# A mean-free second norm, tanh in place of lambda in the scan's drive, and the first norm's epsilon and negation on VectorE

## The chip, the cores and the metric

The kernel runs on one core of one Trainium2 chip. The metric is device microseconds for one execution, the median of several runs. The engines are TensorE (PE in the profile; its weight loads are PEld), VectorE (DVE), ScalarE (ACT), GpSimd (POOL) and SyncE (SP), which issues all DMAs here.

## What is computed

Tokens are 8 sequences of 256 rows of 128 features. A gated recurrence and a binarised feed-forward block, each followed by a layer norm without weights:

```python
h = x * rsqrt(mean(x * x) + 1e-5) * w_norm
u, z = split(h @ W_in.T);  u = silu(u)
lam = sigmoid(u @ W_dt.T + b_dt)
s_t = lam_t * s_{t-1} + (1 - lam_t) * u_t          # along each sequence of 256
x1 = layernorm(x + (x + (s * silu(z)) @ W_out.T))
bw = mean(abs(w), axis=1, keepdims=True) * sign(w) # for w1 and w2
x2 = layernorm(x1 + gelu(x1 @ bw1.T + b1) @ bw2.T + b2)
```

The layer norm is (x - mean) / sqrt(var + 1e-5) over the 128 features.

## The kernel before

The 2048 tokens are taken in four groups g = 0 to 3 of 512 (two sequences, or J = 4 tiles of 128 rows). In the first half of a group's work features lie on the partitions, in C = 2 chunks of 128 x 512; for the norms and the output rows lie on the partitions, in tiles of 128 x 128. Every engine's order is written out by hand, with semaphores between engines, so an instruction that waits holds everything behind it on its engine.

For each chunk ScalarE takes tanh of half the gate product from PSUM into lam (L369, through `gates`), and turns it into lam = 0.5 + 0.5 tanh in place (`lambdas`, L387 on ScalarE, L767 on VectorE for one chunk). VectorE makes the drive s = (lam - 1) u (L798), scans each of the two sequences of 256 in an instruction of its own (L807), and multiplies by silu(z) for both chunks at once (`gate_out`, L816, 128 x 1024). TensorE projects that out (L613). `residual1` on VectorE adds 2x (L830) and takes bn_stats (L821) and bn_aggr (L824) of each tile.

GpSimd's `inverse_deviation1(g)` then has up to four instructions: the negated mean (L299, where ScalarE normalises), variance plus epsilon (L291), power -0.5 (L294), and their product, the shift (L307). ScalarE's `layernorm1` (L412) or VectorE's (L839) makes x1 from these. TensorE transposes x1 (`turn_x1`, L626); ScalarE and VectorE make its high and low part (L426, L846); `ffn_in` (L635, L637), gelu on ScalarE (L369) and `ffn_out` (L647) follow. VectorE's `residual2` adds x1 + b2 (L860), takes the same statistics, GpSimd does the same steps for `inverse_deviation2`, and `layernorm2` (L439 on ScalarE, L873 on VectorE) makes the output. The last group is cut into pieces of 2, 1 and 1 tiles, and the last two have their epsilon added on VectorE (L866).

The scales of w2 are spread over partitions by one product of a matrix of ones with a diagonal of row sums (`spread_scales`, L657); `binarise_w2` (L899) multiplies the signs of the transposed w2 by them. VectorE's queue around this is: x1_lo(0), drive(2,1), drive(3,0), scan(2,1), layernorm1(1,0), gate_out(2), binarise_w2, scan(3,0), x1_lo(1), residual1(2), drive(3,1), add_b2(0), scan(3,1), gate_out(3). TensorE's is: turn_x1(1), spread_scales, ffn_in(0,2), project_out(2), ffn_in(0,3), ffn_in(1, 0 to 2), ffn_out(0), ffn_in(1,3), turn_x1(2).

Of the kernel before, what the change touches and what calls it, by code (L numbers as in the profile page):

```python
# [11 lines left out]
P = 128  # L12
# [4 lines left out]
def gated_scan_then_binary_ffn(nc, x, w_norm, W_inT, W_dtT, b_dt, W_outT, w1, w1T, b1, w2, w2T, b2, out):  # L17
# [52 lines left out]
    eps_by_vector = {(G - 1, 1), (G - 1, 2)}  # L70
# [9 lines left out]
    def half_of(hT, half):  # L80

        return hT[:, half * JH * P:(half + 1) * JH * P]

    with ExitStack() as ctx:
# [6 lines left out]
        def sem(name):  # L91
# [21 lines left out]
        w2T_sb = sb("w2T_sb", [P, HC, D])  # L113
        sign2 = sb("sign2", [P, HC, D])
        w2_sb = sb("w2_sb", [P, H])
        sum2 = sb("sum2", [P, 1])
        diag2 = sb("diag2", [P, D])
        bw2T = sb("bw2T", [P, HC, D])
        b2_sb = sb("b2_sb", [P, D])
        ident = sb("ident", [P, P])  # L120
        ones = sb("ones", [P, P])
# [13 lines left out]
        z = sb("z", [P, G, C, GT])  # L135
        lam = sb("lam", [P, 2, C, GT])
# [4 lines left out]
        stats2 = sb("stats2", [P, G, J, 6])  # L141
# [11 lines left out]
        mv2 = sb("mv2", [P, G, J, 2])  # L153
        vare2 = sb("vare2", [P, G, J])
        rstd2 = sb("rstd2", [P, G, J])
        minus_m2 = sb("minus_m2", [P, G, J])
        shift2 = sb("shift2", [P, G, J])
# [13 lines left out]
        w1_in, w1T_in, b1_in, w2_in, w2T_in, b2_in = (  # L171
            sem(n) for n in ("w1_in", "w1T_in", "b1_in", "w2_in", "w2T_in", "b2_in"))
# [3 lines left out]
        ones_ready = sem("ones_ready")  # L176
# [19 lines left out]
        ulo_ready = sem("ulo_ready")  # L196
        drive_ready = sem("drive_ready")
# [5 lines left out]
        stats2_done = sem("stats2_done")  # L203
        var1_ready = sem("var1_ready")
        vare_ready = sem("vare_ready")
        vare2_ready = sem("vare2_ready")
# [11 lines left out]
        diag2_ready = sem("diag2_ready")  # L218
# [3 lines left out]
        minus_m_ready = sem("minus_m_ready")  # L222
        shift2_ready = sem("shift2_ready")
# [10 lines left out]
        def _(sp):  # L234
# [14 lines left out]
            sp.dma_start(w2T_sb[:], w2T.rearrange("(c p) d -> p c d", p=P)).then_inc(w2T_in, 16)  # L249
# [3 lines left out]
            sp.dma_start(w2_sb[:], w2).then_inc(w2_in, 16)  # L253
# [10 lines left out]
        def _(pool):  # L264
# [6 lines left out]
            nc.gpsimd.memset(ones[:], 1.0).then_inc(ones_ready, 1)  # L271
            pool.wait_ge(power_ready, 1)

# [14 lines left out]
            def inverse_root(dst, mid, var, ready):  # L288

                nonlocal roots  # L290
                nc.gpsimd.tensor_scalar(mid, var, LN_EPS, None, ALU.add).then_inc(vare_ready, 1)  # L291
                roots += 1
                pool.wait_ge(vare_ready, roots)
                nc.gpsimd.tensor_tensor(dst, mid, minus_half[:, 0:dst.shape[1]], ALU.pow).then_inc(ready, 1)  # L294

            roots = 0

            def negate(dst, mean):
                nc.gpsimd.tensor_scalar(dst, mean, -1.0, None, ALU.mult).then_inc(minus_m_ready, 1)  # L299

            def shift(dst, minus_m, rstd, rstd_ready, n, ready):

                nonlocal shifts
                shifts += 1
                pool.wait_ge(minus_m_ready, shifts)
                pool.wait_ge(rstd_ready, n)
                nc.gpsimd.tensor_tensor(dst, minus_m, rstd, ALU.mult).then_inc(ready, 1)  # L307

            def inverse_deviation1(g):
                pool.wait_ge(var1_ready, J * (g + 1))  # L310
                if g in by_scalar1:
                    negate(minus_m1[:, g], mv1[:, g, :, 0])
                inverse_root(rstd1[:, g], vare1[:, g], mv1[:, g, :, 1], rstd1_ready)
                if g in by_scalar1:
                    shift(shift1[:, g], minus_m1[:, g], rstd1[:, g], rstd1_ready, g + 1, shift1_ready)

            def inverse_deviation2(g, i):
                a, b = PIECES[g][i]
                pool.wait_ge(var2_ready, J * g + b)
                if (g, i) in by_scalar:  # L320
                    negate(minus_m2[:, g, a:b], mv2[:, g, a:b, 0])
                if (g, i) in eps_by_vector:
                    pool.wait_ge(vare2_ready, 1 + sorted(eps_by_vector).index((g, i)))
                    nc.gpsimd.tensor_tensor(rstd2[:, g, a:b], vare2[:, g, a:b], minus_half[:, a:b],
                                            ALU.pow).then_inc(rstd2_ready, 1)
                else:
                    inverse_root(rstd2[:, g, a:b], vare2[:, g, a:b], mv2[:, g, a:b, 1], rstd2_ready)
                if (g, i) in by_scalar:
                    shift(shift2[:, g, a:b], minus_m2[:, g, a:b], rstd2[:, g, a:b], rstd2_ready,
                          pieces_before[g] + i + 1, shift2_ready)  # L330

            shifts = 0
# [19 lines left out]
        def _(act):  # L352
# [23 lines left out]
            def gates(g, *chunks):  # L376

                for c in chunks:
                    if g >= 2:
                        act.wait_ge(scan_done, B * (C * (g - 2) + c + 1))  # L380
                    take(("l", g, c), lam[:, g % 2, c], ACT.Tanh, scale=0.5, bias=half_bdt[:, c:c + 1])

            def lambdas(g, *chunks):

                for c in chunks:
                    act.wait_ge(chunk_taken, nth["l", g, c] + 1)
                    nc.scalar.activation(lam[:, g % 2, c], lam[:, g % 2, c], ACT.Copy, bias=0.5,  # L387
                                         scale=0.5).then_inc(lam_ready[g][c], 1)
# [45 lines left out]
            def layernorm2(g, i):  # L434

                act.wait_ge(shift2_ready, 1 + sorted(by_scalar).index((g, i)))
                a, b = PIECES[g][i]
                for j in range(a, b):
                    last = nc.scalar.activation(y[:, g, j], v2[:, g, j], ACT.Identity,  # L439
                                                scale=rstd2[:, g, j:j + 1], bias=shift2[:, g, j:j + 1])  # L440
# [40 lines left out]
            act.wait_ge(w2T_in, 16)  # L481
            nc.scalar.activation(sign2[:], w2T_sb[:], ACT.Sign).then_inc(sign2_ready, 1)
# [38 lines left out]
        def _(pe):  # L521
# [129 lines left out]
            def spread_scales():  # L651

                n = unit("a", 0)
                pe.wait_ge(ones_ready, 1)
                pe.wait_ge(diag2_ready, 1)
# [46 lines left out]
            spread_scales()  # L702
# [18 lines left out]
        def _(dve):  # L721
# [70 lines left out]
            def drive(g, *chunks):  # L792
# [221 lines left out]
```

## Time and profile before

| | us |
|---|---|
| median of 3 runs | 75.23 (74.57 to 75.31) |
| the profiled execution | 74.04 |
| span of the profiled execution, first to last instruction | 72.2 |
| busy: PE, DVE, ACT, POOL | 62.4, 56.6, 50.9, 23.7 |

The difference of 1.84 us between the profiled execution's time and its span lies before the first and after the last instruction. TensorE's granted clock was 0.998 over the span, which is its upper level of 2.4 GHz. All times below are in microseconds from the start of the span unless marked ns. An engine's instructions overlap a little at their ends, so the pitch from one start to the next is shorter than a duration.

### The profile page before, as it was taken

Reading aid. Unit: us, or ns where it says so; the run is one execution under the profiler, and the core shown is the slowest. Engines: PE = TensorE matmul, PEld = TensorE weight load, DVE = VectorE, ACT = ScalarE, POOL = GpSimd, SP = SyncE. Lnnn points to the kernel's source line nnn. Section 1 sums busy time; section 2 is a strip of 40 time slices with the busy share of each in tenths; the row PEclk is TensorE's granted clock in tenths of the full one; section 3 lists DMA queues with packets and bytes.
Section 4 is the critical chain, followed back from the end, with each engine's and each line's share of the span. In section 5 each row is a group of like instructions: output and inputs, shape, how many; then the busy total and the mean of one; then the engine's idle time right before and its main releaser. Section 6 shows DMA issues by size and latency. Waiting matters only on the chain.

```text
span 72.2 us, 1208 instructions
## 1 busy us (share of the span) xinstructions
PE 62.4 (86%) x370; PEld 51.4 (71%) x370; DVE 56.6 (78%) x170; ACT 50.9 (70%) x99; POOL 23.7 (33%) x46
## 2 busy tenths in 40 slices
PE   1999999999999999994999999946999999999000
PEld 1985874487458988963886989926989998998000
DVE  0348779999999999995599999993993469588950
ACT  6135789998979988469999999365499427973100
POOL 4080794000000006922600005835417002867530
PEclk9999999999999999999999999999999999999999
DMA  0869996000000000000000000000000300006322
GB/s 0 207 202 350 284 331 190 0 0 0 0 5 0 0 9 0 0 0 5 0 0 0 0 0 9 0 0 0 0 0 0 124 21 0 9 0 197 98 73 73
DMA packets 6886, 3.95 MB, mean 55 GB/s; under 512 B 736, under 2 KB 6496, under 8 KB 6880
## 3 DMA queue, kind: packets, MB, share of 16 engines
q1 hardware_dynamic: 6880, 3.87, 18.8%
q8 instruction: 3, 0.05, 0.3%
q14 instruction: 3, 0.02, 0.1%
HBM read 2.82 MB, written 1.05 MB: 54 GB/s over the span
## 4 chain that ended last, share of the span: by engine, by line
PE 52%; DVE 21%; POOL 10%; ACT 7%; issue 5%; POOLq 1%; DVEq 0%
PE rows L647 12%; PE wide L599 10%; PE wide L663 5%; DVE s L807 5%; PE wide L550 4%; DVE stats L821 4%; PE wide L556 4%; PE wide L551 4%; POOL rstd L294 4%; ACT x L412 3%; PE wide L635 3%; PE wide L637 3%; PE rows L613 2%; POOL minus_m L299 2%; DVE s L798 2%
## 5 line engine op out<-in xcount | busy, mean ns | idle before, releaser
L647 PEld LDWEIGHTS rows<-bw2T,hid 128*128 128x128 f32 x128 | 14.9, 192 | 0.3
L647 PE MATMUL rows<-bw2T,hid 128*128 128x128 f32 x128 | 15.0, 275 | 0.0
L299 POOL TENSOR_SCALAR minus_m<-mv 128x4 f32<-128x4 f32 (+1 forms) x6 | 2.6, 440 | 34.6 <-DVE mv L824 34.6
L369 ACT ACTIVATE hid<-wide,b_sb,alpha 128x512 f32<-128x512 f32 x16 | 11.5, 775 | 2.8 <-PE wide L637 2.8
L807 DVE TENSOR_TENSOR_SCAN s<-lam,s 128x256 f32<-128x256 f32 x16 | 10.1, 672 | 0.0
L294 POOL TENSOR_TENSOR rstd<-vare,minus_half 128x4 f32<-128x4 f32 (+1 forms) x9 | 8.9, 983 | 0.8
L550 PE MATMUL wide<-hT_hi,win_lo 128*128 128x512 f32 (+1 forms) x20 | 8.1, 417 | 0.0
L613 PEld LDWEIGHTS rows<-wout_sb,gated 128*128 128x128 f32 x64 | 7.6, 192 | 0.4 <-DVE gated L816 0.2
L613 PE MATMUL rows<-wout_sb,gated 128*128 128x128 f32 x64 | 7.8, 276 | 0.0
L821 DVE BATCH_NORM_STATS2 stats<-v 128x6 f32<-128x128 f32 x32 | 7.3, 283 | 0.4
L599 PE MATMUL wide<-u,wdt_sb 128*128 128x512 f32 x16 | 7.4, 597 | 0.1
L551 PE MATMUL wide<-hT_hi,win_hi 128*128 128x512 f32 (+1 forms) x20 | 6.8, 355 | 0.0
L412 ACT ACTIVATE x<-v,shift,rstd 128x128 f32<-128x128 f32 x10 | 4.3, 487 | 3.6 <-POOL shift L307 3.6
L635 PE MATMUL wide<-x1T_hi,sign 128*128 128x512 f32 x16 | 6.7, 422 | 0.0
L556 PE MATMUL wide<-hT_lo,win_hi 128*128 128x512 f32 x16 | 6.3, 406 | 0.0
L637 PE MATMUL wide<-x1T_lo,sign 128*128 128x512 f32 x16 | 6.3, 395 | 0.0
L846 DVE TENSOR_TENSOR x1T_lo<-turn,x1T_hi 128x512 fp32r<-128x512 f32 x4 | 2.7, 683 | 4.5 <-ACT x1T_hi L426 4.5
L285 POOL TENSOR_TENSOR rms_inv<-meansq,minus_half 128x4 f32<-128x4 f32 (+1 forms) x5 | 4.6, 923 | 4.6 <-DVE meansq L729 4.5
L369 ACT ACTIVATE lam<-wide,half_bdt 128x512 f32<-128x512 f32 x8 | 5.5, 682 | 0.7 <-PE wide L599 0.4
L798 DVE SCALAR_TENSOR_TENSOR s<-lam,u 128x512 f32<-128x512 f32 x8 | 5.3, 675 | 0.1
L439 ACT ACTIVATE y<-v,shift,rstd 128x128 f32<-128x128 f32 x10 | 4.2, 486 | 1.7 <-POOL shift L307 1.6
L729 DVE CUSTOM_DVE_ANT_0 square<-x_sb 128x128 f32<-128x128 f32 x12 | 2.8, 287 | 3.2 <-DMA x_sb<-in_x 3.2
(76 smaller groups left out, 122.2 us busy)
## 6 DMA issues: line engine op xcount, KB each, us to landing
x_sb<-in_x SPq DMA_DIRECT2D x3, 256.0 KB, 4.2
w_sb<-in_w SPq DMA_DIRECT2D x2, 256.0 KB, 5.2
out_y<-y SPq DMA_DIRECT2D x2, 256.0 KB, 2.3
out_y<-y SPq DMA_DIRECT2D x4, 128.0 KB, 1.8
x_sb<-in_x SPq DMA_DIRECT2D x2, 128.0 KB, 2.2
win_sb<-in_W_inT SPq DMA_DIRECT2D x1, 256.0 KB, 2.9
wdt_sb<-in_W_dtT SPq DMA_DIRECT2D x1, 256.0 KB, 4.4
w2T_sb<-in_w2T SPq DMA_DIRECT2D x1, 256.0 KB, 4.6
```

The source lines that it names most:

```text
L294: nc.gpsimd.tensor_tensor(dst, mid, minus_half[:, 0:dst.shape[1]], ALU.pow).then_inc(ready, 1)
L369: nc.scalar.activation(dst, wide[i % BANKS][:], func, **more).then_inc(chunk_taken, 1)
L550: nc.tensor.matmul(dst, win_lo[:, e:e + P], h, start=(half != 1), stop=False)
L551: nc.tensor.matmul(dst, win_hi[:, e:e + P], h, start=False, stop=False)
L556: nc.tensor.matmul(wide[nth[kind, g, c] % BANKS][:], win_hi[:, e:e + P], hT_lo[:, g % 2], start=False, stop=True).then_inc(chunk_ready, 1)
L599: last = nc.tensor.matmul(dst, wdt_sb[:, k, c * P:(c + 1) * P], u[:, g, k], start=(k == 0), stop=(k == C - 1))
L613: last = nc.tensor.matmul(rows[n % ROW_BANKS][:, j], gated[:, g % 2, k, j * P:(j + 1) * P], wout_sb[:, k], start=(k == 0), stop=(k == C - 1))
L635: nc.tensor.matmul(dst, w, x1T_hi[:, g % 2], start=True, stop=False)
L637: nc.tensor.matmul(dst, w, x1T_lo[:, g % 2], start=False, stop=True).then_inc(chunk_ready, 1)
L647: last = nc.tensor.matmul(rows[n % ROW_BANKS][:, j - a], hid[:, g % 2, c, j * P:(j + 1) * P], bw2T[:, c], start=(c == 0), stop=(c == HC - 1))
L807: nc.vector.tensor_tensor_scan(s[:, g % 2, c, at], lam[:, g % 2, c, at], s[:, g % 2, c, at], 0.0, ALU.mult, ALU.subtract).then_inc(scan_do ...
L821: nc.vector.bn_stats(stats[:, g, j], v[:, g, j]).then_inc(done, 1)
```

## The change

- The second norm becomes mean-free. x1 has no mean by its own norm, b2 is centred once on VectorE (`centre_b2`), and w2 is centred over its output features. For that the signs of the untransposed w2 are multiplied by (identity - 1/128) scaled by the row means of abs(w2): `centre_w2`, four 128 x 128 products instead of one, after which `binarise_w2` is a copy. The transposed w2 is no longer loaded.
- `residual2` takes one multiply-and-sum per tile (tensor_tensor_reduce, as L729 does in the first stage), with 1/128 and epsilon folded in. GpSimd has the power alone, and `layernorm2` is a product alone.
- In the first norm epsilon and the negated mean are two small VectorE instructions behind bn_aggr; GpSimd has power and product.
- tanh goes to a tile of its own, th. The drive is (th - 1) u, twice the old one, and `gate_out` carries the factor 0.5 in a scalar_tensor_tensor. The first column of each sequence in lam is zeroed once, so that one scan of 512 runs over both sequences, and `lambdas` writes the other 255 columns of each.

```diff
-            sp.dma_start(w2T_sb[:], w2T.rearrange("(c p) d -> p c d", p=P)).then_inc(w2T_in, 16)
+            sp.dma_start(w2_sb[:], w2).then_inc(w2_in, 16)
...
             def inverse_deviation1(g):
-                pool.wait_ge(var1_ready, J * (g + 1))
-                if g in by_scalar1:
-                    negate(minus_m1[:, g], mv1[:, g, :, 0])
-                inverse_root(rstd1[:, g], vare1[:, g], mv1[:, g, :, 1], rstd1_ready)
+                pool.wait_ge(vare1_ready, g + 1)
+                nc.gpsimd.tensor_tensor(rstd1[:, g], vare1[:, g], minus_half[:], ALU.pow).then_inc(rstd1_ready, 1)
...
-            def spread_scales():
+            def centre_w2():
...
-                nc.tensor.matmul(rows[n % ROW_BANKS][:, 0], ones[:], diag2[:], start=True,
-                                 stop=True).then_inc(rows_ready, 1)
+                for c in range(HC):
+                    last = nc.tensor.matmul(rows[n % ROW_BANKS][:, c], sign2[:, c * P:(c + 1) * P], spread2[:],
+                                            start=True, stop=True)
+                last.then_inc(rows_ready, 1)
...
             def scan(g, *chunks):
...
-                    for b in range(B):
-                        at = slice(b * SEQ, (b + 1) * SEQ)
-                        nc.vector.tensor_tensor_scan(s[:, g % 2, c, at], lam[:, g % 2, c, at], s[:, g % 2, c, at],
-                                                     0.0, ALU.mult, ALU.subtract).then_inc(scan_done, 1)
+                    nc.vector.tensor_tensor_scan(s[:, g % 2, c], lam[:, g % 2, c], s[:, g % 2, c],
+                                                 0.0, ALU.mult, ALU.subtract).then_inc(scan_done, 1)
...
+                dve.wait_ge(var1_ready, J * (g + 1))
+                nc.vector.tensor_scalar(vare1[:, g], mv1[:, g, :, 1], LN_EPS, None, ALU.add).then_inc(vare1_ready, 1)
+                if g in by_scalar1:
+                    nc.vector.tensor_scalar(minus_m1[:, g], mv1[:, g, :, 0], -1.0, None,
+                                            ALU.mult).then_inc(minus_m1_ready, 1)
...
             def residual2(g, i):
...
-                statistics(v2, stats2, stats2_done, mv2, g, range(a, b), var2_ready)
...
+                    nc.vector.tensor_tensor_reduce(square2[:, j % 2], v2[:, g, j], v2[:, g, j], 1.0 / D, LN_EPS,
+                                                   ALU.mult, ALU.add, vare2[:, g, j:j + 1]).then_inc(var2_ready, 1)
...
+            def centre_b2():
+
+                dve.wait_ge(b2_in, 16)
+                nc.vector.tensor_reduce(sum_b2[:], b2_sb[:], AX_X, ALU.add).then_inc(sum_b2_ready, 1)
...
             sums_of_w2()
+            centre_b2()
             lambdas(0, 0)
```

## Rows read from the trace of the kernel before

**Rows 1.** Windows: start and end, length, busy of each engine (instructions), PE clock, DMA.
```profile
49.40:66.70 17.30, 17.27 (x136) 16.37 (x136) 11.78 (x45) 11.16 (x21) 7.65 (x18) 1.00 0.12 36
66.70:72.20 5.50, 0.00 (x0) 0.00 (x0) 2.58 (x11) 0.32 (x1) 1.75 (x3) 0.98 0.27 83
```

**Rows 2.** Waits: engine and line, what it waited for, total us, times, longest us.
```profile
DVE x1T_lo L846 <- ACT x1T_hi L426: 4.5, 3, 1.6
...
ACT x L412 <- POOL shift L307: 3.6, 2, 1.9
...
PE turn L626 <- ACT x L412: 2.5, 2, 1.5
```

**Rows 3.** Timeline of POOL, first norm: start, us, engine, line, instruction, [idle before].
```profile
27.75 1.12 POOL L299 TENSOR_SCALAR minus_m<-mv 128x4 f32<-128x4 f32 x1 [16.11 <-DVE mv L824]
...
29.55 1.32 POOL L294 TENSOR_TENSOR rstd<-vare,minus_half 128x4 f32<-128x4 f32 x1
31.02 0.20 POOL L307 TENSOR_TENSOR shift<-minus_m,rstd 128x4 f32<-128x4 f32 x1
...
34.24 1.04 POOL L294 TENSOR_TENSOR rstd<-vare,minus_half 128x4 f32<-128x4 f32 x1
```

**Rows 4.** Timeline of DVE while POOL works for group 0.
```profile
27.58 1.19 DVE L816 TENSOR_TENSOR gated<-s,z 128x1024 f32<-128x1024 f32 x1
...
29.29 0.68 DVE L798 SCALAR_TENSOR_TENSOR s<-lam,u 128x512 f32<-128x512 f32 x1
```

**Rows 5.** Timeline of DVE and POOL around the first norm of group 2.
```profile
43.57 0.36 DVE L824 BATCH_NORM_AGGREGATE mv<-stats 128x2 f32<-128x6 f32 x4
...
45.02 1.26 DVE L807 TENSOR_TENSOR_SCAN s<-lam,s 128x256 f32<-128x256 f32 x2
45.27 1.26 POOL L294 TENSOR_TENSOR rstd<-vare,minus_half 128x4 f32<-128x4 f32 x1
...
46.68 0.92 POOL L307 TENSOR_TENSOR shift<-minus_m,rstd 128x4 f32<-128x4 f32 x1
```

**Rows 6.** Groups by line and shape: busy us, mean ns of one, idle before.
```profile
L807 DVE TENSOR_TENSOR_SCAN s<-lam,s 128x256 f32<-128x256 f32 x16 | 10.1, 672 | 0.0
...
L613 PE MATMUL rows<-wout_sb,gated 128*128 128x128 f32 x64 | 7.8, 276 | 0.0
```

**Rows 7.** Timeline of PE and DVE around spread_scales and binarise_w2.
```profile
39.20 0.39 PE L657 MATMUL rows<-diag,ones 128*128 128x128 f32 x2
...
39.71 0.68 DVE L899 SCALAR_TENSOR_TENSOR bw2T<-sign,rows 128x512 f32<-128x512 f32 x1
```

**Rows 8.** DMA issue of b2, its time to landing, and lambdas(0,0) on DVE.
```profile
8.56 0.43 SPq L255 DMA_DIRECT2D b_sb<-in_b  x1
...
b_sb<-in_b SPq DMA_DIRECT2D x1, 64.0 KB, 4.4
...
13.80 0.42 DVE L767 TENSOR_SCALAR lam<-lam 128x512 f32<-128x512 f32 x1
```

**Rows 9.** The end: timeline of PE, DVE and POOL, and the chain's last DVE row.
```profile
61.13 5.54 PE L647 MATMUL rows<-bw2T,hid 128*128 128x128 f32 x48
...
64.98 0.42 DVE L860 TENSOR_TENSOR v<-x1b,rows 128x256 f32<-128x256 f32 x1 [0.16 <-PE rows L647]
...
67.35 0.29 DVE L860 TENSOR_TENSOR v<-x1b,rows 128x128 f32<-128x128 f32 x1
...
68.52 0.66 POOL L324 TENSOR_TENSOR rstd<-vare,minus_half 128x1 f32<-128x1 f32 x1 [0.40 <-DVE vare L866]
...
69.21 0.35 DVE y L873
```

**Rows 10.** Timeline of the first stage: tensor_tensor_reduce on DVE beside a power on POOL.
```profile
9.59 1.08 POOL L285 TENSOR_TENSOR rms_inv<-meansq,minus_half 128x4 f32<-128x4 f32 x1
...
9.72 0.28 DVE L729 CUSTOM_DVE_ANT_0 square<-x_sb 128x128 f32<-128x128 f32 x1
...
9.93 0.28 DVE L729 CUSTOM_DVE_ANT_0 square<-x_sb 128x128 f32<-128x128 f32 x1
```

More of the change, by code:

```diff
@@ L112, in gated_scan_then_binary_ffn @@
         b1_sb = sb("b1_sb", [P, HC])
-        w2T_sb = sb("w2T_sb", [P, HC, D])
-        sign2 = sb("sign2", [P, HC, D])
         w2_sb = sb("w2_sb", [P, H])
+        sign2 = sb("sign2", [P, H])
         sum2 = sb("sum2", [P, 1])
-        diag2 = sb("diag2", [P, D])
+        centring = sb("centring", [P, D])
+        spread2 = sb("spread2", [P, D])
         bw2T = sb("bw2T", [P, HC, D])
         b2_sb = sb("b2_sb", [P, D])
+        sum_b2 = sb("sum_b2", [P, 1])
+        b2_centred = sb("b2_centred", [P, D])
         ident = sb("ident", [P, P])
-        ones = sb("ones", [P, P])
         minus_half = sb("minus_half", [P, J])
@@ L270, in _ @@
                                     pattern=[[-1, P]], channel_multiplier=1).then_inc(ident_ready, 1)
-            nc.gpsimd.memset(ones[:], 1.0).then_inc(ones_ready, 1)
+            pool.wait_ge(ident_ready, 1)
+            nc.gpsimd.tensor_scalar(centring[:], ident[:], 1.0, -1.0 / D, ALU.mult, ALU.add).then_inc(centring_ready, 1)
             pool.wait_ge(power_ready, 1)
+            nc.gpsimd.memset(lam[:].rearrange("p k c (b t) -> p (k c b) t", b=B)[:, :, 0], 0.0).then_inc(lam_zeroed, 1)
             def inverse_rms(g, a, b):
@@ L319, in inverse_deviation2 @@
                 pool.wait_ge(var2_ready, J * g + b)
[L320 to L332, printed above, removed]
+                nc.gpsimd.tensor_tensor(rstd2[:, g, a:b], vare2[:, g, a:b], minus_half[:, a:b],
+                                        ALU.pow).then_inc(rstd2_ready, 1)
             inverse_rms(0, 0, 2)
@@ L815, in gate_out @@
                     dve.wait_ge(rows_ready, unit("s", g - 2) + 1)
-                nc.vector.tensor_tensor(gated[:, g % 2], s[:, g % 2], z[:, g], ALU.mult).then_inc(gated_ready, 1)
-            def statistics(v, stats, done, mv, g, tiles, ready):
-                for j in tiles:
-                    nc.vector.bn_stats(stats[:, g, j], v[:, g, j]).then_inc(done, 1)
-                for j in tiles:
-                    dve.wait_ge(done, J * g + j + 1)
-                    nc.vector.bn_aggr(mv[:, g, j], stats[:, g, j]).then_inc(ready, 1)
+                nc.vector.scalar_tensor_tensor(out=gated[:, g % 2], in0=s[:, g % 2], scalar=0.5, in1=z[:, g],
+                                               op0=ALU.mult, op1=ALU.mult).then_inc(gated_ready, 1)
             def residual1(g):
@@ L832, in residual1 @@
                 dve.wait_ge(rows_taken, n + 1)
-                statistics(v1, stats1, stats1_done, mv1, g, range(J), var1_ready)
+                for j in range(J):
+                    nc.vector.bn_stats(stats1[:, g, j], v1[:, g, j]).then_inc(stats1_done, 1)
+                for j in range(J):
+                    dve.wait_ge(stats1_done, J * g + j + 1)
+                    nc.vector.bn_aggr(mv1[:, g, j], stats1[:, g, j]).then_inc(var1_ready, 1)
+                dve.wait_ge(var1_ready, J * (g + 1))
[3 more added lines that the diff above has]
+                                            ALU.mult).then_inc(minus_m1_ready, 1)
             def layernorm1(g, half):
@@ L862, in residual2 @@
                 dve.wait_ge(rows_taken, n + 1)
[L863 to L867 removed]
+                for j in range(a, b):
+                    if J * g + j >= 2:
+                        dve.wait_ge(var2_ready, J * g + j - 1)
+                    nc.vector.tensor_tensor_reduce(square2[:, j % 2], v2[:, g, j], v2[:, g, j], 1.0 / D, LN_EPS,
+                                                   ALU.mult, ALU.add, vare2[:, g, j:j + 1]).then_inc(var2_ready, 1)
             def layernorm2(g, i):
```

106 lines of the change are left out of this document (47 added, 59 removed).

## The prediction

> **What bounds the kernel now.** The waits come first. ScalarE waited 3.6 us in two stretches (1.9 and so 1.7) for GpSimd's shift, and TensorE 2.5 us in two stretches (1.5 and 1.0) for the x1 that ScalarE makes from it [rows 2]. These are the first norms of groups 0 and 2. Apart from them TensorE runs nearly without a break: from 49.4 to 66.7 it is busy 17.27 of 17.30 us [rows 1], at the upper clock. Then it is done, and 5.5 us follow in which it has nothing: the last statistics, power, product and store [rows 1]. So three things can be won: the two waits, 2.5 us at most, and part of the tail. TensorE's own work stands in the way of more.
>
> Next, what the waits are made of. For group 0 GpSimd starts the negated mean at 27.75 and ends the shift at 31.22 [rows 3]; for group 2 the last bn_aggr ends at 43.93 and the shift ends at 47.60 [rows 5]. The reader is to see that these instructions work on four columns and still take 1.12, 1.32 or 0.92 us. The power took 1.04 at 34.24 and 1.32 at 29.55 [rows 3]. The long ones lie beside VectorE instructions with two operands in SBUF: the negation began at 27.75 inside gate_out and ended 0.10 after it (27.58 + 1.19 = 28.77, and 28.87); the power of 29.55 began inside a drive that ends at 29.97 and ended 0.91 later [rows 3, 4]; the shift of 46.68 ended at 47.60 behind gate_out(3). So a GpSimd instruction that starts inside such a VectorE instruction waits for its end, and then gets in between two of them: the power behind the drive was let in although the next VectorE instruction followed at once. That decides what shorter GpSimd work is worth here.
>
> **VectorE ahead of the first norm.** centre_b2 adds a reduction and a product of 128 x 128. A 128 x 128 instruction has a pitch of 0.21 (9.72 to 9.93) [rows 10]; with a wait for its own result I estimate 0.5 us. The merged scans give some back: one of 256 takes 0.672 [rows 6] and a pair 1.26 [rows 5], so the second adds 0.588, 0.084 less than its own length. That bounds the fixed part that one start less can save: nothing, or 0.08. I take 0.06 for each of the four pairs ahead of residual1(0), so 1.20 for a scan of 512. lambdas(0,0) takes 0.42 for 512 columns [rows 8]; its new form of two rows of 255 is not in this trace. The nearest row is that one, so I take no change; the upper bound is the 0.68 of a 512-column instruction with two operands [rows 4], 0.26 more. VectorE then reaches the first norm 0.5 - 0.24 = 0.26 us later.
>
> By the Trainium skill, VectorE: DVE Perf Modes, section Mode 2×_2P, a single-source fp32 instruction keeps the doubled rate if the outermost dimension of both sides is even, which two rows of 255 meet; no row here shows that pattern. By it the 0.42 stays.
>
> **The shift of group 0.** From bn_aggr's end (27.67, 0.08 before the negation) to the shift's end it was 3.55. After: VectorE adds epsilon at once and starts gate_out(1) about 0.16 later; the power starts about 0.3 after bn_aggr, inside it, and is held to 0.16 + 1.19 = 1.35 [rows 4]. It ends 0.91 later, at 2.26, the product starts 0.14 on, at 2.40, inside the drive behind u_low (0.60 pitch, then 0.68: it ends at 2.55) and ends at 2.64. With 0.03 of latency this is 2.67. The gain is 0.88, less the 0.26: x1(0) comes 0.62 us earlier, within the 1.0 that TensorE waits. gate_out(1) itself ends at 29.31 instead of 28.77, which delays project_out(1) by some 0.2; TensorE still reaches turn_x1(0) before x1(0) is there. VectorE's two additions to residual1 (about 0.2 for each of groups 0 and 1) fit into the 1.6 that it waited for the high part of x1(0) [rows 2].
>
> **The centring products.** TensorE has four products instead of one ahead of ffn_in(0,2): 8 records against 2. Records of this shape follow each other at 0.112 (48 of them in 5.54, less 0.16 by which the last outlasts its pitch [rows 9]; one is 0.276 long [rows 6]), so that is 0.90 instead of 0.22. Before, they began at 39.20 and binarise_w2 at 39.71, when VectorE was free for it [rows 7]. After, they begin 0.62 earlier, at 38.58, and end at 38.58 + 0.90 + 0.16 for the last one's end = 39.64; binarise_w2 starts at 39.70, where VectorE, 0.62 and one merged scan ahead, would have been free at 39.03. So VectorE stalls 0.67, and what is queued behind binarise_w2 is scan(3,0), x1_lo(1) and residual1(2): the gain of group 0 is given back there. project_out(2), behind the same products, moves by 0.68 - 0.62, so hardly at all. One merged scan remains: residual1(2) comes 0.06 earlier. The copy in binarise_w2 reads 512 columns from PSUM as before (0.68 [rows 7]); I cost the swap at nothing, with VectorE's next wait as the only place where it could show.
>
> **The shift of group 2.** 43.93 to 47.60 was 3.67. After: drive(3,1) runs from 0.16 to 0.84 (0.68 [rows 4]) and holds the power; 0.84 + 0.91 = 1.75; the product starts at 1.89, inside scan(3,1), which now is one instruction of 1.2 from 1.37 to 2.57. Whether a scan holds GpSimd too is a bound on both sides. The power of 45.27 lay in two scans and took 1.26 instead of 1.04 [rows 3, 5], so I take that it does: 2.66, with latency 2.69, a gain of 0.98. If not, the product ends near 2.1, and 0.6 more is won. With the 0.06 TensorE gets x1(2) 1.04 us earlier; it would itself arrive 1.5 earlier than it started before, so a gap of 0.5 remains. From there to 66.7 its work is the same and unbroken [rows 1], so the 1.04 is kept to TensorE's end.
>
> **The tail.** Before, TensorE ended at 66.67 and the last product began at 69.21, 2.54 later: VectorE was still busy with the third-last piece, took v2 of the last at 67.35, and the power began at 68.52 [rows 9]. After, a tile needs one multiply-and-sum (0.28, and its sum read within 0.29 [rows 10]) instead of three instructions, and VectorE is free when TensorE ends: v2 0.09 behind it (as the 0.09 from 64.89 to 64.98, with 1.79 of TensorE's records left [rows 9]), 0.32 later the multiply-and-sum, 0.29, 0.13 to the power, 0.68 for it: 1.51, and I take 1.55. The gain is 1.0.
>
> The wider edits on ScalarE (a product instead of a product and a sum) and the load of w2T that is no longer made I cost at nothing: the first hides behind TensorE's unbroken work after 49.4 [rows 1], and no wait for that load is among the long ones.
>
> **Sum.** 1.04 + 1.0 = 2.04 us off the profiled execution's 74.04: 72.0. The median of the runs stood 1.19 above that execution, so 75.23 - 2.04 = 73.2.
>
> **The rivals.**
> *GpSimd holds VectorE in the tail.* Multiply-and-sum has two SBUF operands where bn_stats had one. If the power of piece (3,0), about 0.7 long, held the next tile's, each of the last two pieces would wait, and the tail's gain would fall from 1.0 to about 0.35: 73.85. Against it: the power that began at 9.59 did not delay the multiply-and-sums of 9.72 and 9.93, which kept their pitch of 0.21 [rows 10]. The Trainium skill, SBUF — State Buffer, section "SBUF: two separate sides", states this rule: whichever of the two starts first has the shared port pair for its whole instruction. By it the time would be 73.85; the trace agrees for VectorE first and not for GpSimd first.
> *The power starves.* If it does not get in between drive(3,1), add_b2(0) and the scan, it starts at 2.57, ends at 3.5, and the product lies under gate_out(3) until 3.85: no gain at group 2, and 75.23 - 1.0 = 74.2. Against it: the power of 29.55 got in between two.
> *The other side: b2 is late.* centre_b2 waits for b2 in the middle of VectorE's queue, where before it was waited for only ahead of add_b2(0). It was issued at 8.56 and took 4.4 [rows 8], so it landed near 12.96; VectorE gets there at 13.80. Issued one DMA earlier, it has a slack of 0.84 or more. Every microsecond past 13.80 goes to everything behind. The change decides to slower when it eats 2.04 us, from a landing at 15.8, 7.3 after its issue; over 1% slower from 16.6. Its own load took 4.4, so little speaks for it.
> *More is won.* The scan holds nothing: 73.2 - 0.6 = 72.6.
>
> **How the numbers follow.** Forecast 0.60; tail held 0.12; starved 0.10; more won 0.10; b2 late 0.04; something else 0.04. The range takes in the scan's two bounds and the slow lambdas(0,0) (73.5), the tail rival and the starved power, and a few tenths on the low side for VectorE's stall at binarise_w2: 72.2 to 74.2. A measurement of this kernel can tell about 1% from no change, so faster means below 74.48: forecast, tail, more won and half of the starved power, 0.87; same (the other half and the mild end of the last two) 0.08; slower 0.05.
>
> **What would show it.** In the new profile: the power of group 0 about 2 us long, ending 0.9 behind gate_out(1); a VectorE wait of 0.5 to 0.7 ahead of binarise_w2 for TensorE; a TensorE gap of some 0.5 ahead of turn_x1(2) and of a few tenths ahead of turn_x1(0); the last product about 1.55 behind TensorE's end. I am wrong if centre_b2 waits for a DMA, if TensorE has a gap after 50 us, or if a multiply-and-sum in the tail takes longer than 0.3 us beside a power.

## The result and the profile after

The changed kernel takes 71.15 us (median of 4 runs, 70.97 to 72.35) against 74.9 us before on the same chip: a ratio of 0.9511, 95% interval 0.9426 to 0.9596. Ratios here and below leave out the runs that lie over 1.5% above the fastest of their kernel. The median is 2.05 us under the forecast and below its range. Every wait that the prediction named became shorter, and TensorE after 49 us remained without a break.

The profiled execution of the changed kernel took 72.35, the longest of its runs, and most of the excess lies in its first 12 us. So its rows are used only for the late windows, and for the rest those of a second execution of the same kernel (71.30, run as e1 below).

Windows of the changed kernel, the answer to [rows 1] (start and end, length, busy of each engine, PE clock, DMA):

```profile
49.30:66.60 17.30, 17.26 (x136) 16.36 (x136) 12.37 (x57) 10.44 (x21) 5.72 (x7) 1.00 0.15 40
66.60:70.60 4.00, 0.00 (x0) 0.00 (x0) 1.46 (x7) 0.00 (x0) 1.10 (x3) 0.77 0.34 95
```

TensorE's last stretch is as long as before; the stretch behind it went from 5.50 to 4.00 us. Waits of the changed kernel, second execution (total us, times, longest), the answer to [rows 2]:

```profile
ACT x L386 <- POOL shift L298: 1.3, 2, 0.8
...
DVE bw2T L886 <- PE rows L631: 0.5, 1, 0.5
...
PE turn L599 <- ACT x L386: 0.4, 1, 0.4
```

ScalarE's wait for the shift fell from 3.6 to 1.3, TensorE's for x1 from 2.5 to 0.4, and VectorE has the new wait ahead of `binarise_w2`. GpSimd for groups 0 and 2 in that execution (start, us, engine, line, instruction, idle before), the answer to [rows 3, 5]:

```profile
28.24 1.98 POOL L294 TENSOR_TENSOR rstd<-vare,minus_half 128x4 f32<-128x4 f32 x1 [16.60 <-DVE vare L808]
30.36 0.25 POOL L298 TENSOR_TENSOR shift<-minus_m,rstd 128x4 f32<-128x4 f32 x1
...
44.10 1.45 POOL L294 TENSOR_TENSOR rstd<-vare,minus_half 128x4 f32<-128x4 f32 x1 [8.28 <-DVE vare L808]
45.70 0.72 POOL L298 TENSOR_TENSOR shift<-minus_m,rstd 128x4 f32<-128x4 f32 x1
```

VectorE beside it:

```profile
27.59 0.36 DVE L806 BATCH_NORM_AGGREGATE mv<-stats 128x2 f32<-128x6 f32 x4
...
28.14 1.22 DVE L792 SCALAR_TENSOR_TENSOR gated<-s,z 128x1024 f32<-128x1024 f32 x1
...
39.64 0.69 DVE L886 COPY bw2T<-rows 128x512 f32<-128x512 f32 x1 [0.51 <-PE rows L631]
...
43.46 0.36 DVE L806 BATCH_NORM_AGGREGATE mv<-stats 128x2 f32<-128x6 f32 x4
...
45.21 1.22 DVE L783 TENSOR_TENSOR_SCAN s<-lam,s 128x512 f32<-128x512 f32 x1
```

The power of group 0 ends at 30.22, 0.86 behind the end of `gate_out(1)` at 29.36, inside which it started; the product of group 2 ends at 46.42, with the merged scan (46.43). bn_aggr to shift takes 2.66 and 2.60, where 3.55 and 3.67 stood. The tail of that execution, the answer to [rows 9]; TensorE ended at 65.49:

```profile
65.59 0.29 DVE L839 TENSOR_TENSOR v<-x1b,rows 128x128 f32<-128x128 f32 x1 [0.27 <-PE rows L620]
65.91 0.29 DVE L845 CUSTOM_DVE_ANT_0 square<-v 128x128 f32<-128x128 f32 x1
...
66.29 0.55 POOL L303 TENSOR_TENSOR rstd<-vare,minus_half 128x1 f32<-128x1 f32 x1 [0.22 <-DVE vare L845]
...
66.88 0.29 DVE y L852
```

The executions differ by almost 2 us in the first stage, whatever the kernel, so places are compared from the start of `project_out(1)` on TensorE (its first record, 29.18 us in the trace of before). TensorE comes to it without a gap in every trace of the table, so it does not move with VectorE. All are differences of rows of the timelines; "tail" is TensorE's end to the start of the last product, "end" from there to the end of the span.

| | before | changed (e1) | second norm (e3) | first norm (e4) | drive (e5) | both norms (e10) | scan split (e6) | b2 later (e9) |
|---|---|---|---|---|---|---|---|---|
| bn_aggr of group 0 ends | -1.52 | -1.75 | -1.53 | -1.51 | -1.78 | -1.52 | -1.75 | -1.66 |
| bn_aggr to shift, group 0 | 3.56 | 2.66 | 3.55 | 2.66 | 4.08 | 2.66 | 2.67 | 2.66 |
| turn_x1(0) starts | 4.35 | 3.23 | 4.33 | 3.47 | 4.61 | 3.46 | 3.23 | 3.31 |
| bn_aggr to shift, group 2 | 3.67 | 2.60 | 3.67 | 2.07 | 3.63 | 2.08 | 2.08 | 2.08 |
| turn_x1(2) starts | 20.16 | 18.45 | 20.73 | 17.68 | 20.27 | 18.27 | 17.95 | 18.02 |
| TensorE ends | 37.49 | 35.79 | 38.07 | 35.11 | 37.61 | 35.62 | 35.29 | 35.36 |
| tail | 2.54 | 1.39 | 1.39 | 2.19 | 2.56 | 1.39 | 1.39 | 1.40 |
| end | 2.97 | 2.60 | 2.60 | 2.63 | 3.02 | 2.60 | 2.61 | 2.61 |
| median us | 74.5 | 71.28 | 73.34 | 71.03 | 74.22 | 70.94 | 70.66 | 70.42 |

In the first profiled execution of the changed kernel (72.35 us) the eight places read, from the top, -1.46, 2.67, 3.52, 2.60, 18.76, 36.10, 1.39 and 2.60.

### The profile page after: what moved, and what is told of

The parts are those of the page before. It is cut to its first block, busy times and chain, and to the rows that moved or that the text cites. A ratio compares the mean times of both kernels' runs of the same rounds, so it can differ in the third digit from the quotient of the medians.

```text
span 70.6 us, 1216 instructions
## 1 busy us (share of the span) xinstructions
PE 64.1 (91%) x376; PEld 53.4 (76%) x376; DVE 55.8 (79%) x169; ACT 50.0 (71%) x99; POOL 18.8 (27%) x29
## 3 DMA queue, kind: packets, MB, share of 16 engines
HBM read 2.56 MB, written 1.05 MB: 51 GB/s over the span
## 4 chain that ended last, share of the span: by engine, by line
PE 31%; DVE 21%; POOL 8%; issue 7%; ACT 4%; POOLq 1%; DVEq 0%
PE rows L620 13%; DVE s L783 5%; POOL rstd L294 5%; PE turn L599 3%; PE wide L608 3%; PE wide L610 3%; ACT x L386 3%; PE rows L586 3%; DVE stats L803 2%; DVE s L775 2%; DVE u_lo L760 2%; POOL rstd L303 2%; DVE v L799 2%; POOL shift L298 1%; DVE gated L792 1%
## 5 line engine op out<-in xcount | busy, mean ns | idle before, releaser
L294 POOL TENSOR_TENSOR rstd<-vare,minus_half 128x4 f32<-128x4 f32 x4 | 5.8, 1456 | 32.1 <-DVE vare L808 32.1
L783 DVE TENSOR_TENSOR_SCAN s<-lam,s 128x512 f32<-128x512 f32 x8 | 9.7, 1218 | 0.0
L523 PE MATMUL wide<-hT_hi,win_lo 128*128 128x512 f32 (+1 forms) x20 | 9.1, 457 | 0.0
L303 POOL TENSOR_TENSOR rstd<-vare,minus_half 128x2 f32<-128x2 f32 (+2 forms) x7 | 5.4, 786 | 11.1 <-DVE vare L845 11.1
L524 PE MATMUL wide<-hT_hi,win_hi 128*128 128x512 f32 (+1 forms) x20 | 7.9, 394 | 0.0
L341 ACT ACTIVATE th<-wide,half_bdt 128x512 f32<-128x512 f32 x8 | 5.5, 688 | 0.6 <-PE wide L572 0.4
L523 PEld LDWEIGHTS wide<-hT_hi,win_lo 128*128 128x128 f32 x20 | 4.8, 242 | 1.2 <-issue 0.6
L524 PEld LDWEIGHTS wide<-hT_hi,win_hi 128*128 128x128 f32 x20 | 4.8, 240 | 0.9 <-issue 0.5
L775 DVE SCALAR_TENSOR_TENSOR s<-th,u 128x512 f32<-128x512 f32 x8 | 5.3, 679 | 0.0
L341 ACT ACTIVATE u<-wide 128x512 f32<-128x512 f32 x8 | 4.7, 606 | 0.7 <-PE wide L529 0.5
```

Of the source, the lines that this page charges most:

```text
L294: nc.gpsimd.tensor_tensor(rstd1[:, g], vare1[:, g], minus_half[:], ALU.pow).then_inc(rstd1_ready, 1)
L341: nc.scalar.activation(dst, wide[i % BANKS][:], func, **more).then_inc(chunk_taken, 1)
L523: nc.tensor.matmul(dst, win_lo[:, e:e + P], h, start=(half != 1), stop=False)
L524: nc.tensor.matmul(dst, win_hi[:, e:e + P], h, start=False, stop=False)
L775: nc.vector.scalar_tensor_tensor(out=s[:, g % 2, c], in0=th[:, g % 2, c], scalar=1.0, in1=u[:, g, c], op0=ALU.subtract, op1=ALU.mult).then ...
L783: nc.vector.tensor_tensor_scan(s[:, g % 2, c], lam[:, g % 2, c], s[:, g % 2, c], 0.0, ALU.mult, ALU.subtract).then_inc(scan_done, 1)
```

## The experiments

**Each kernel again.** The changed kernel and the one before, unchanged.

> The changed kernel, unchanged, for a second trace. In its first trace the products of 256 columns between 7.1 and 10.7 us had a pitch of 0.213 instead of 0.117, behind a gap of 0.40 us in which TensorE waited for the second half of x. Theory 1 (those 1.3 us belong to that execution): this trace has the pitch of 0.117, project_gate(0) begins near 10.5 instead of 11.9, TensorE ends near 65.2, the time is 71.0. Theory 2 (the change itself slows the first stage): pitch 0.213 again and about 72.3.

> The kernel before, unchanged. Its profiled execution took 74.04, its other runs 74.3 to 75.3. Theory 1 (the median stands above the profiled execution because the first stage of some executions runs at the lower TensorE clock, whatever the kernel): ratio 1.00; if this trace is of an execution of 75 or more, it has the pitch of 0.213 between 7 and 10 us. Theory 2 (the spread comes from somewhere else, such as the store at the end or the norms): the first stage is as in the first trace and the difference lies behind 30 us.

The changed kernel: 71.28 us, ratio 0.9579 (0.9518 to 0.964). The one before: 74.45, ratio 1.0007 (0.9965 to 1.005). Over 7 to 18 runs of a series the kernel before has medians of 74.41 to 74.54, so the 75.23 from which the forecast subtracted was 0.7 too high.

TensorE's products of 256 columns in the first stage follow each other at 0.117 us again in e1 and at 0.213 in e2, whose profiled execution took 75.21: the slow stretch belongs to an execution, not to a kernel. The granted clock between 7 and 10.7 us reads 1.00 in both, and that the stretch runs at the lower clock, as theory 1 of e2 has it, is therefore not shown.

**The parts alone.** e3 takes the mean-free second norm into the kernel before (with `centre_b2`, the centring products and the multiply-and-sums):

```diff
-                statistics(v2, stats2, stats2_done, mv2, g, range(a, b), var2_ready)
+                    nc.vector.tensor_tensor_reduce(square2[:, j % 2], v2[:, g, j], v2[:, g, j], 1.0 / D, LN_EPS,
+                                                   ALU.mult, ALU.add, vare2[:, g, j:j + 1]).then_inc(var2_ready, 1)
```

> The kernel before with the mean-free second norm alone (centred w2 and b2, multiply-and-sum, power alone on GpSimd). Theory 1 (the four centring products stall VectorE ahead of scan(3,0), and that costs at group 2 what they take): binarise_w2 starts 0.6 later than 39.7, x1(2) comes 0.6 later, the tail is 1.0 to 1.15 shorter: about 0.4 us in all, ratio 0.995. Theory 2 (the products are hidden): 1.0 to 1.2 us, ratio 0.985.

e4 takes epsilon and the negated mean of the first norm to VectorE, and nothing else:

```diff
+                nc.vector.tensor_scalar(vare1[:, g], mv1[:, g, :, 1], LN_EPS, None, ALU.add).then_inc(vare1_ready, 1)
+                    nc.vector.tensor_scalar(minus_m1[:, g], mv1[:, g, :, 0], -1.0, None,
```

> The kernel before with epsilon and negation of the first norm on VectorE alone. Theory 1 (GpSimd's chain is the term): the shift of group 0 about 2.65 behind bn_aggr instead of 3.55, that of group 2 about 2.65 instead of 3.67; without the centring products both gains add up at turn_x1(2): 1.5 us, ratio 0.98, the end from 66.7 as before. Theory 2 (VectorE's added instructions and the power held by gate_out eat it): 0.5 us or less, ratio 0.995.

e5 takes the tanh drive, the merged scans and the factor in `gate_out` alone:

```diff
+                    nc.vector.scalar_tensor_tensor(out=s[:, g % 2, c], in0=th[:, g % 2, c], scalar=1.0, in1=u[:, g, c],
+                                                   op0=ALU.subtract, op1=ALU.mult).then_inc(drive_ready, 1)
```

> The kernel before with the tanh drive, the merged scans and gate_out's factor alone. Theory 1 (this part gives little, and its merged scan holds GpSimd's product longer at group 2): the first bn_aggr ends 0.2 to 0.4 earlier against project_out(1), the product of group 2 is as late as before or later; 0 to 0.5 us, ratio 0.995 to 1.0. Theory 2 (the drive carries what was won beyond the forecast): 1 us or more, ratio 0.985 or less.

Medians 73.34, 71.03 and 74.22 us; ratios 0.9873 (0.9804 to 0.9942), 0.9566 (0.9485 to 0.9648) and 0.9968 (0.9935 to 1.0001). The first norm's two small instructions on VectorE are as fast alone as the whole change. Of e4 1.5 us were expected and 3.5 came: turn_x1(2) starts 2.48 earlier, 0.90 from the shift of group 0 and 1.60 from that of group 2, which here meets two scans of 256 and takes 2.07 instead of the 2.65 expected; 0.35 come in the tail and 0.34 behind it, where nothing was edited, and some 0.4 lie ahead of project_out(1). The second norm gains 1.15 in the tail and 0.37 behind it and gives 0.57 back at turn_x1(2), where VectorE waits for the centring products: theory 1 by place, though the 1.2 us of the medians are nearer to theory 2. The row of e3:

```profile
40.88 0.69 DVE L895 COPY bw2T<-rows 128x512 f32<-128x512 f32 x1 [0.51 <-PE rows L643]
```

The drive alone leaves the time as it was. Its x1(0) is even 0.26 later: GpSimd's old chain of four, with the shift as its last, reaches into the merged scan(2,0), which began at 30.43 and ended at 31.65, and the shift ends with it; the row of e5:

```profile
30.91 0.73 POOL L314 TENSOR_TENSOR shift<-minus_m,rstd 128x4 f32<-128x4 f32 x1
```

**The whole change without the drive.** e10 has both norms and keeps sigmoid's drive and the scans of 256.

> The whole change without the tanh drive and its merged scans: the mean-free second norm, and epsilon and negation on VectorE. Theory 1, the parts add up by place: VectorE reaches the first norm as in before (statistics end 1.53 ahead of project_out(1)), the shift of group 0 takes 2.66 and that of group 2 2.07 behind its statistics, turn_x1(0) starts 3.47 and turn_x1(2) 18.2 after project_out(1), TensorE ends at 35.6, the last product begins 1.39 later: 70.9 us, against 71.2 of the whole change and 70.66 of that with the last scan split. Then the tanh drive as it was put in gains nothing. Theory 2, the tanh drive carries part of the gain: 71.5 or more.

70.94 us, ratio 0.9507 (0.9446 to 0.9568); turn_x1(2) 18.27, TensorE's end 35.62, the tail 1.39. Theory 1 is borne out in each place. Against e10 the changed kernel, which has the drive as well, starts turn_x1(0) 0.23 earlier and turn_x1(2) 0.18 later: the drive gained nothing there.

**The last merged scan.** e6 is the changed kernel, with only scan(3,1) in two instructions again:

```diff
+                    if (g, c) in split_scan:
+                        for b in range(B):
+                            at = slice(b * SEQ, (b + 1) * SEQ)
+                            last = nc.vector.tensor_tensor_scan(s[:, g % 2, c, at], lam[:, g % 2, c, at], s[:, g % 2, c, at],
```

> The changed kernel with scan(3,1) alone in two instructions of 256 again, so that GpSimd's product of group 2, which began 0.4 to 0.5 into the scan and took 0.72, can get in between them. Theory 1 (a scan holds GpSimd for its whole length): the product takes 0.20 and ends 0.5 earlier, TensorE's gap of 0.40 ahead of turn_x1(2) is gone, 0.4 us less: ratio to the kernel before 0.95 where the changed kernel had 0.955. Theory 2 (the scan only slows GpSimd, in proportion): product as before, no difference.

70.66 us, ratio 0.9499 (0.9445 to 0.9552). GpSimd in e6:

```profile
43.80 1.45 POOL L295 TENSOR_TENSOR rstd<-vare,minus_half 128x4 f32<-128x4 f32 x1 [8.28 <-DVE vare L816]
45.40 0.20 POOL L299 TENSOR_TENSOR shift<-minus_m,rstd 128x4 f32<-128x4 f32 x1
```

The product, 0.72 long beside the merged scan, takes 0.20: it began beside the first of the two scans, which ran from 44.91 to about 45.58, and ended with it, as in e1 it ended with the merged one. turn_x1(2) comes 0.50 earlier. TensorE's waits in e6 (all of them):

```profile
PE wide L639 <- POOL ident L271: 1.5, 1, 1.5
PE wide L530 <- DVE hT_lo L734: 0.6, 1, 0.6
PE rows L508 <- DVE xs L718: 0.2, 1, 0.2
PE wide L524 <- DVE win_lo L711: 0.2, 1, 0.2
```

All four are of the first stage. The wait for x1 is gone from the list: from the first gate product to its end TensorE has gaps of 0.2 us at most, and all but only its own work left.

**Where the centring products stand.** e7 is the changed kernel with them ahead of `project_gate_by_parts(3, 1)` and `project_out(2)` ahead of ffn_in(0,2):

```diff
             project_in("z", 3, 0, 1)
+            centre_w2()
             project_gate_by_parts(3, 1)
...
             turn_x1(1)
-            centre_w2()
+            project_out(2)
             ffn_in(0, 2)
-            project_out(2)
```

> The changed kernel with the four centring products ahead of project_gate_by_parts(3,1), and project_out(2) ahead of ffn_in(0,2). Theory 1 (the centring products stand in VectorE's way ahead of scan(3,0)): VectorE's wait of 0.51 for them is gone, residual1(2) starts 0.4 to 0.5 earlier, TensorE's gap of 0.40 ahead of turn_x1(2) is gone: 0.4 us less than the changed kernel. Theory 2 (they cost TensorE's time alone, 0.68 wherever they stand): no difference beyond 0.1.

71.25 us, ratio 0.9574 (0.9529 to 0.9619): nothing gained, as theory 2 has it. VectorE in e7:

```profile
38.90 0.68 DVE L886 COPY bw2T<-rows 128x512 f32<-128x512 f32 x1
...
41.22 0.69 DVE L824 TENSOR_TENSOR x1T_lo<-turn,x1T_hi 128x512 fp32r<-128x512 f32 x1 [0.50 <-ACT x1T_hi L400]
```

The wait of 0.51 for TensorE is gone and one of 0.50 stands two instructions later: turn_x1(1) starts at 9.04 instead of 8.35, since it now stands behind the four products, and ScalarE's high part follows it.

**centre_b2 in VectorE's idle time.** e9 is e6 with

```diff
             sums_of_w2()
-            centre_b2()
...
+            centre_b2()
             binarise_w2()
```

> The kernel of e6_last_scan_split with centre_b2 moved from the early part of VectorE's queue to just ahead of binarise_w2, where VectorE waited 0.51 us for TensorE. Theory 1: with the tanh drive VectorE no longer waits for lam, so its early queue runs unbroken and the 0.53 us of centre_b2 count in full: the end of residual1(0)'s statistics, 1.75 us ahead of the start of project_out(1) in e6, comes 2.1 to 2.3 ahead. Theory 2: centre_b2 is absorbed by other waits there, as it was with the second norm alone (1.53 with and without it): the 1.75 stays. Under both TensorE has little left to win, since its gaps in e6 are 0.1 ahead of turn_x1(0), 0.2 ahead of turn_x1(1) and 0.05 ahead of turn_x1(2): the time goes from 70.66 to no lower than 70.4.

70.42 us, ratio 0.9443 (0.9375 to 0.951), the lowest of all medians, though not told apart from e6, and TensorE's end is 0.07 later than there. VectorE in e9:

```profile
10.69 0.69 DVE L718 TENSOR_TENSOR xs<-x_sb,rms_inv 128x512 f32<-128x512 f32 x1 [0.52 <-issue]
...
12.17 0.69 DVE L866 TENSOR_REDUCE sum<-w_sb 128x4 f32<-128x512 f32 x1
...
39.10 0.69 DVE L894 COPY bw2T<-rows 128x512 f32<-128x512 f32 x1
```

Ahead of the copy the wait is filled, as meant. The end of bn_aggr did not move to -2.1: it is at -1.66. In this execution VectorE idles 0.52 ahead of that xs and about 0.2 ahead of the sum (the instruction before it began at 11.30 and has a pitch of 0.66), where e6 has 0.11 and none. So the 0.53 that went out was taken up by waits in the same stretch, and theory 2 holds by its number. Whether another execution would show the gain of theory 1 is open.

**GpSimd undisturbed.** e11 is the changed kernel with two waits:

```diff
+            dve.wait_ge(shift1_ready, 1)
             gate_out(1)
...
+            dve.wait_ge(shift1_ready, 3)
             drive(3, 1)
```

> The changed kernel, with VectorE waiting for the shift ahead of gate_out(1) and ahead of drive(3,1), so that nothing of VectorE lies beside the power and the product of groups 0 and 2. Theory 1, GpSimd is held by VectorE's instructions with two operands in SBUF: the power takes 1.0 instead of 1.98 and 1.45, the product 0.2 instead of 0.72, and the shift is there 1.6 to 1.7 behind the statistics in both groups instead of 2.67 and 2.60. Theory 2, GpSimd's times are its own: 2.6 stays. The time of the whole says little: VectorE is 1.3 us later twice.

```profile
29.28 1.01 POOL L294 TENSOR_TENSOR rstd<-vare,minus_half 128x4 f32<-128x4 f32 x1 [17.40 <-DVE vare L808]
30.43 0.20 POOL L298 TENSOR_TENSOR shift<-minus_m,rstd 128x4 f32<-128x4 f32 x1
...
46.40 1.01 POOL L294 TENSOR_TENSOR rstd<-vare,minus_half 128x4 f32<-128x4 f32 x1 [7.68 <-DVE vare L808]
47.55 0.20 POOL L298 TENSOR_TENSOR shift<-minus_m,rstd 128x4 f32<-128x4 f32 x1
```

In both groups the power takes 1.01 and the product 0.20, and the shift is there 1.63 behind bn_aggr. The rest of the 2.66 and 2.60 is time that VectorE's instructions held GpSimd. (The whole took 73.8, with VectorE waiting 1.39 us twice.)

**Padding.** e8 is the kernel before with seven memsets of one column at the head of VectorE's queue; e12 is e6 with eighteen in GpSimd's.

```diff
+            for i in range(18):
+                nc.gpsimd.memset(scratch[:, i:i + 1], 0.0)
```

> The kernel before with seven one-column memsets at the head of VectorE's queue, where it waits for x until 2.98 in any case. In both traces of the kernel before VectorE stands still for 0.26 us ahead of the v2 of piece (3,1), and the end waits 0.5 us for TensorE's sequencer; with the first norm's edit alone both shrink (0 and 0.2), though neither place was edited. Theory 1 (these stalls depend on where in the instruction stream they fall): with the stream shifted the 0.26 is gone or elsewhere, 0.3 us or less. Theory 2 (they belong to the waits there): both as in the kernel before, ratio 1.00.

> The kernel of e6_last_scan_split with 18 memsets of one column each in GpSimd's queue behind the powers of the first stage, where GpSimd has nothing for over 10 us. GpSimd then has 47 instructions; the kernels with 46 or 47 took 2.97 to 3.03 us from the start of the last product to the end of the span, those with 29 to 39 took 2.55 to 2.65. Theory 1: the end follows the number of GpSimd's instructions: 2.63 goes to 3.0 and the time from 70.66 to 71.0. Theory 2: it has another cause: 2.63 and 70.66 stay.

e8: 74.07 us, ratio 0.9957 (0.9928 to 0.9987), as theory 1 has it for the stall. First the row of before, then that of e8, of the same instruction, v2 of the second-last tile:

```profile
66.41 0.29 DVE L860 TENSOR_TENSOR v<-x1b,rows 128x128 f32<-128x128 f32 x1 [0.26 <-issue]
```

```profile
67.05 0.27 DVE L861 TENSOR_TENSOR v<-x1b,rows 128x128 f32<-128x128 f32 x1
```

The stall of 0.26 goes when only the instructions far ahead of it are more, and the tail is 2.19 instead of 2.54, as in e4, where nothing of the tail was edited. The end of the span stays 3.00 behind the last product's start. e12: 70.09 to 72.05 us over 4 runs, not told apart from e6; the end is 2.60 behind the last product's start, as without the padding, so the number of GpSimd's instructions is not what sets it.

## Why the prediction missed, point by point

The mechanism of each shift and of the tail was right; the failed step is "VectorE ahead of the first norm", and the base was off beside it. Within one series the changed kernel has 71.28 and the one before 74.54. Of the 1.92 between 73.2 and 71.28 the base is 0.69 (75.23 - 74.54), and the rest a gain of 3.26 where 2.04 was expected; from 74.54 the same sum would have given 72.5. By place the second execution of the changed kernel against the profile of before gives 1.70 at TensorE's end, 1.15 in the tail and 0.37 behind it: 3.22. Of the 1.18 that this lies over the 2.04, the failed step is 0.49, the end 0.37, the tail 0.15, and the products with the shift of group 2 the rest.

**VectorE ahead of the first norm: wrong.** It was to be 0.26 later and was 0.23 earlier (-1.52 to -1.75). The prices were near: `centre_b2` took 0.53 (13.98 to 14.51 in e1) for 0.5; lambdas(0,0) on 510 columns took 0.42, as before; a scan of 512 has a pitch of 1.14 against 1.18 for the pair, 0.18 saved on four instead of 0.24. What failed was to add them up as if VectorE's queue were unbroken. In before it was not: drive(1,0) waits for lam, which ScalarE only finishes at 20.97. First ScalarE's and VectorE's rows of before:

```profile
20.34 0.63 ACT L387 ACTIVATE lam<-lam 128x512 f32<-128x512 f32 x1
```

```profile
19.66 1.22 DVE L816 TENSOR_TENSOR gated<-s,z 128x1024 f32<-128x1024 f32 x1
21.00 0.69 DVE L798 SCALAR_TENSOR_TENSOR s<-lam,u 128x512 f32<-128x512 f32 x1
```

Those of e1 (the reduction ahead of `centre_b2`, its two instructions, lambdas(0,0), `gate_out(0)` and the drive), and the reduction of before:

```profile
12.21 0.68 DVE L858 TENSOR_REDUCE sum<-w_sb 128x4 f32<-128x512 f32 x1
...
13.98 0.28 DVE L876 TENSOR_REDUCE sum_b<-b_sb 128x1 f32<-128x128 f32 x1
14.30 0.29 DVE L878 SCALAR_TENSOR_TENSOR b_centred<-sum_b,b_sb 128x128 f32<-128x128 f32 x1
14.51 0.42 DVE L744 TENSOR_SCALAR lam<-th 128x510 f32<-128x510 f32 x1
...
20.26 1.22 DVE L792 SCALAR_TENSOR_TENSOR gated<-s,z 128x1024 f32<-128x1024 f32 x1
21.39 0.68 DVE L775 SCALAR_TENSOR_TENSOR s<-th,u 128x512 f32<-128x512 f32 x1
```

```profile
12.02 0.68 DVE L880 TENSOR_REDUCE sum<-w_sb 128x4 f32<-128x512 f32 x1
```

From `gate_out(0)` to the drive are 1.34 us in before; in e1, where the drive needs only th, they are 1.13. So in before all that follows hangs on ScalarE's lam, and what lies ahead of the wait has slack, some 0.2. The other part of what `centre_b2` costs is won back ahead of it: the reduction of the weights began 17.16 ahead of project_out(1) in before and 17.49 in e1, 0.33 earlier against TensorE. In that stretch both engines wait for others, and by other amounts in each execution: VectorE stood 0.53 ahead of the xs at 10.75 in before and 0.31 in e1. Counted together from before to e1: 0.53 later by `centre_b2`, 0.33 earlier by the reduction, 0.21 by the wait for lam and 0.18 by four scans, which makes 0.19 of the 0.23 measured. e3, with `centre_b2` and without the drive, has 17.49 too; there gate_out(0) comes 0.18 later than in before, the wait for lam takes that up, and bn_aggr stays at -1.53. The drive alone (e5) wins 0.21 at that wait and 0.09 at the two pairs of scans behind it, together 0.30, for the 0.26 by which it has bn_aggr earlier (-1.78). Whether the edit or the execution brings the 0.33 is open: six executions without `centre_b2` ahead of lambdas(0,0) have 16.90 to 17.30, and of seven with it there five have 17.48 or 17.49 and two 17.21 and 17.30. The slack is not without end. In the changed kernel, where the reduction comes later, VectorE's queue behind it is unbroken and each delay shows: bn_aggr is at -1.54 in e12 and -1.46 in the first profiled execution. Even that is 0.06 later, not the 0.26 of the sum.

**The shift of group 0: right.** 2.67 forecast, 2.66 measured, the power ended 0.86 behind `gate_out(1)` (0.91 in the sum); e11 shows the hold. turn_x1(0) came 1.12 earlier instead of 0.62: the 0.49 of the step above (0.26 + 0.23).

**The centring products: right, with their size.** VectorE waited 0.51 for 0.67; the products stand at 0.82 in the timeline (from 38.54 to 39.36, where the next product starts) for 0.90. But as the whole chain stood 0.49 earlier, this gain passed through to group 2 as well. e3 has the price on its own, 0.57 at turn_x1(2), and e7 shows that it is TensorE's time: elsewhere they delay turn_x1(1).

**The shift of group 2: right.** 2.69 forecast, 2.60 measured. The open question, whether a scan holds GpSimd, is settled by e6: the merged one does, for 0.5, and in two instructions it costs next to nothing. The gap ahead of turn_x1(2) was to be 0.5 and is 0.4. TensorE's end came 1.70 earlier for 1.04: 0.49 from VectorE, 0.09 from the shift, the rest from the shorter wait at `binarise_w2`.

**The tail: right, a little long.** 1.39 for 1.55: the power took 0.55 instead of 0.68, and the multiply-and-sum was read 0.22 after its start. Of the 1.15 won, 0.35 are not the edit's: the stall of 0.26 ahead of v2 and what follows it vanish by padding alone (e8). The rival that GpSimd holds VectorE there fell: the multiply-and-sum at 65.02 in e1 lies inside a power that began at 64.85, and its sum was read after 0.22 as elsewhere. First the two powers of that row in e1, then VectorE:

```profile
64.85 1.22 POOL L303 TENSOR_TENSOR rstd<-vare,minus_half 128x2 f32<-128x2 f32 x2 [1.05 <-DVE vare L845]
```

```profile
65.02 0.29 DVE L845 CUSTOM_DVE_ANT_0 square<-v 128x128 f32<-128x128 f32 x1
65.24 0.08 DVE L845 DVE_READ_ACCUMULATOR2_ANT vare<- 128x1 f32 x1
```

The Trainium skill, SBUF — State Buffer, section "SBUF: two separate sides", would let the first holder keep the shared ports for its whole instruction; e11 bears that out for VectorE first, and this row does not for GpSimd first.

**Behind the last product: not expected.** The sum has no term for it, and it is 0.37 less. The kernels with either norm changed have 2.60 to 2.63, the unchanged one (twice), the padded and the drive alone 2.97 to 3.02. SyncE's waits at the program's end (total us, times, longest) show where, first before and then e1:

```profile
SPq L84 <- DMA out_y<-y: 1.4, 1, 1.4
...
SPq L84 <- PEq L84: 0.5, 1, 0.5
```

```profile
SPq L87 <- DMA out_y<-y: 1.5, 1, 1.5
...
SPq L87 <- PEq L87: 0.2, 1, 0.2
```

The last store takes as long; the wait that closes the program behind it is 0.5 in before, in e2 and in e8 and 0.2 in the others. In the drive alone the store's wait is 1.8 instead. Neither padding moves it. Why the closing wait is shorter stays open.

**The parts overlap.** e3 and e4 alone gain 1.2 and 3.5 (74.54 - 73.34, 74.54 - 71.03), both together 3.6 (e10), 1.1 less than the sum. The stall in the tail and the shorter end, 0.35 and 0.37, come with either one and count once. From project_out(1) on, the three gain 0.9, 3.1 and 3.4 by the table, 0.6 less than the sum, and these two cover that. The rest lies ahead of project_out(1), where executions differ.

**b2 late** did not come: `centre_b2` began at 13.98, 0.20 behind the instruction ahead of it. **The power starves** did not either: it started inside drive(3,1) and ended in 1.45.

## What to carry to other kernels

Before terms are added up along a queue, look for the waits in that queue that another engine paces: an added instruction ahead of one costs nothing up to the length of the wait, and an edit that removes the wait gives that length besides its own. Small GpSimd instructions between VectorE's two-operand ones are worth moving, and a longer VectorE instruction beside them can cost more than the start it saves: here splitting one scan again was worth 0.5 us at TensorE's end. Moving the bias's centring into a wait as well was not told apart from that. Take the base from many runs, and compare places from a common event, since the first stage varies by more than a term of the sum.

## What the runs showed of the hardware

- A GpSimd power of 128 x 4 takes 1.01 alone (e11), 1.45 when it starts in a VectorE drive, 1.98 when it starts in a `gate_out` (both e1). Its product takes 0.20 alone (e11), 0.20 beside a scan of 256 (e6) and 0.72 beside a scan of 512 (e1).
- VectorE can stall 0.26 us for nothing that the profile shows, at a place that goes away when seven tiny instructions are put at the head of its queue (before and e8).
- In the first profiled execution of the changed kernel TensorE's products of 256 columns in the first stage followed each other at 0.213 us, in that of before at 0.117. The second execution of the kernel before had 0.213 too, that of the changed kernel 0.117. Ahead of the slow stretch TensorE had waited 0.40 us for the second half of x, in both executions. The granted clock of that stretch reads 1.00 in all four.
